# Experts of a macaron block: the second product from rounded parts and rests, three one-pass products in place of one float32 product

**Trace summary.** The page is one execution under the profiler, slowest core; times in us unless marked ns, Lnnn a source line. Parts: engine busy times, 40 slices in busy tenths (PEclk is TensorE's granted clock), DMA queues, the critical chain, the costliest instruction groups (busy, mean ns, idle before and its releaser), DMA issues.

```text
span 1362.8 us, 25046 instructions
## 1 busy us (share of the span) xinstructions
PE 1204.4 (88%) x6900; PEld 888.3 (65%) x6901; DVE 664.6 (49%) x2076; ACT 524.5 (38%) x1005; POOL 410.2 (30%) x328
## 2 busy tenths in 40 slices
PE   4553999999968999999999999999986399999997
PEld 4442999999954445555555546455443399999997
DVE  5673222222224876777777777867742422222221
ACT  4000222222212175566666566656653022222221
POOL 2777444444431010020303020120202334444444
PEclk9999999999988599999999999999988599999999
DMA  8736988888855935453435454454001588888885
GB/s 273 238 103 197 219 211 209 210 210 212 213 109 117 164 48 109 79 131 70 124 68 125 79 110 95 86 133 64 32 21 43 147 212 214 214 211 210 212 209 111
DMA packets 139880, 199.03 MB, mean 146 GB/s; under 512 B 18464, under 2 KB 77856, under 8 KB 139552
## 3 DMA queue, kind: packets, MB, share of 16 engines
q1 hardware_dynamic: 110320, 159.61, 45.8%
q0 software_dynamic: 27456, 36.46, 14.1%
q10 hardware_dynamic: 2032, 2.12, 0.9%
HBM read 136.13 MB, written 63.87 MB: 147 GB/s over the span
## 4 chain that ended last, share of the span: by engine, by line
PE 72%; DVE 8%; issue 6%; POOL 5%; ACT 5%; DMA 2%; ACTq 1%; SPq 0%; POOLq 0%; DVEq 0%
PE ps L592 19%; PE ps L603 18%; PE ps L830 7%; PE ps L866 7%; PE ps L886 6%; POOL xs_lists L454 4%; PE ps L731 4%; DVE mx L855 3%; PE ps L582 2%; ACT probs L873 2%; PE ps L932 2%; PE ps L738 2%; ACT scratch L717 1%; DVE stats L291 1%; PE ps L357 1%
## 5 line engine op out<-in xcount | busy, mean ns | idle before, releaser
L855 DVE TENSOR_REDUCE mx<-ps 128x1 f32<-128x512 f32 x512 | 333.1, 685 | 131.3 <-PE ps L830 129.7
L873 ACT ACTIVATE probs<-ps 128x512 f32<-128x512 f32 x512 | 293.5, 602 | 210.5 <-PE ps L866 203.1
L592 PE MATMUL ps<-xT,scratch 128*128 128x128 f32 x2304 | 283.4, 277 | 0.0
L603 PE MATMUL ps<-w2s,parts 128*128 x1152 | 272.2, 379 | 0.0
L592 PEld LDWEIGHTS ps<-xT,scratch 128*128 128x128 f32 x2304 | 271.6, 194 | 0.1
L635 DVE TENSOR_SCALAR attn<-ps,wrow 128x256 f32<-128x256 f32 x144 | 69.7, 484 | 408.6 <-PE ps L603 279.0
L830 PE MATMUL ps<-kst,qst 128*128 128x512 f32 x512 | 255.7, 513 | 8.8 <-DVE mx L855 6.4
L866 PE MATMUL ps<-qst,kst 128*128 128x512 f32 x512 | 217.0, 427 | 9.1 <-ACT probs L873 6.4
L603 PEld LDWEIGHTS ps<-w2s,parts 128*128 128x128 f32 x1152 | 208.1, 191 | 22.3
L621 ACT ACTIVATE parts<-ps 128x512 f32<-128x512 f32 x144 | 86.0, 597 | 208.8 <-PE ps L592 208.8
L325 POOL TENSOR_TENSOR rstd<-veps,mhalf 128x4 f32<-128x4 f32 x24 | 24.7, 1028 | 466.0 <-DVE veps L300 465.9
(11 more groups left out here) (147 smaller groups left out, 896.3 us busy)
## 6 DMA issues: line engine op xcount, KB each, us to landing
scratch<-in_L_ffn_W SPq DMA_DIRECT2D x144, 512.0 KB, 4.1
parts<-xs_lists SPq DMA_DIRECT2D x144, 130.0 KB, 2.5
qst<-qk_parts SPq DMA_DIRECT2D x96, 128.0 KB, 4.4
kst<-qk_parts SPq DMA_DIRECT2D x90, 128.0 KB, 5.9
qk_parts<-parts SPq DMA_DIRECT2D x28, 256.0 KB
qk_parts<-scratch SPq DMA_DIRECT2D x28, 256.0 KB
x<-in_L_attn_X SPq DMA_DIRECT2D x8, 512.0 KB, 4.5
w2s<-in_L_ffn_W SPq DMA_DIRECT2D x8, 512.0 KB, 6.2
```

What stands on the lines that cost most here:

```text
L592: mm = nc.tensor.matmul(ps[:, 2 + w, j * P:(j + 1) * P], w1_ring[:, (u + 3) % 4, c, j * P:(j + 1) * P], xsT[:, w, c * P:(c + 1) * P], star ...
L603: mm = nc.tensor.matmul(ps[:, 6 + w, 0:D], hidT[:, w, c * P:(c + 1) * P], w2s[:, ds(e, 1), c:c + 1, :].rearrange("p a b f -> p (a b f)"), ...
L855: nc.vector.tensor_reduce(mx[:, U % 2, col:col + 1], ps[:, max_bank(U, s), :], AXX, ALU.max).then_inc(s_red, 1)
L873: nc.scalar.activation(probs[:, (32 * U + s) % PSLOTS, :], ps[:, 4 + s % 2, :], ACT.Exp, scale=LOGIT_SCALE).then_inc(s_exp, 1)
```

**Old kernel.**

- median of 3 runs (lowest to highest): 1370.99 us (1363.15 to 1371.43)
- profiled execution, its span: 1364.65 us, 1362.8 us
- mean granted TensorE clock (1 is full): 0.962
- busy: TensorE, DVE, ScalarE, GpSimd: 1204.4, 664.6, 524.5, 410.2 us
- chain that ended last, by engine: TensorE 72%, DVE 8%, issue 6%, GpSimd 5%, ScalarE 5%, DMA 2%
- chain, first product, second product of the experts: 19%, 18% of the span
- from 1140 to 1330 us (experts, second time): TensorE busy, granted clock, DMA share: 190.00 of 190.00 us, 1.00, 0.86
- from 0 to 160 us (first routing, start of the experts): TensorE, DVE, GpSimd busy: 87.55, 83.07, 95.11 us

**Computes.**

```python
def _L0_ffn_ref(x, Wg, W1, W2):
    xt = x.reshape(B * T, D)
    probs = jax.nn.softmax(xt @ Wg, axis=-1)
    topw, topi = jax.lax.top_k(probs, 2)
    topw = topw / jnp.sum(topw, axis=-1, keepdims=True)
    combine = jnp.sum(jax.nn.one_hot(topi, E) * topw[..., None], axis=1)
    h = jax.nn.relu(jnp.einsum('nd,edf->enf', xt, W1))
    y = jnp.einsum('enf,efd->end', h, W2)
    return jnp.einsum('ne,end->nd', combine, y).reshape(x.shape)

x = x + 0.5 * _L0_ffn_ref(_layernorm(x), Wg, W1, W2)
x = x + _L0_attn_ref(_layernorm(x), W_qkv, b_qkv, W_out, b_out)
x = x + 0.5 * _L0_ffn_ref(_layernorm(x), Wg, W1, W2)
```

**Patch.** The float32 second product `hidT @ W2` becomes `hidT_h @ w2h + hidT_h @ w2l + hidT_l @ w2h`, all in the one-pass form (F32R), where `_h` is the value rounded to that form and `_l` what the rounding left. ScalarE's relu writes `hidT_h`, and DVE makes `hidT_l`. W2 is loaded through two raw buffers; in each batch of the first routing ScalarE rounds one expert's W2 and DVE subtracts. `w2l` shares its memory with K's stack of attention, so it is stored to DRAM at the start of the first experts and loaded back after the last scores of attention. Two thirds of the constant rows of K's stack are written after the first experts in place of the start. `w1_ring` and `part2` move to other memory.

```diff
+        w2_raw = scratch[:, 0:2 * FC * D].rearrange("p (r c d) -> p r c d", r=2, c=FC)
+        w2l = kst[:, 0:2].rearrange("p u g s -> p (u g s)").rearrange("p (e c d) -> p e c d", e=E, c=FC)
...
             def pe(eng):
                 eng.wait_ge(r.tabs, 1)
-                eng.wait_ge(s_w, 16 * E)
+                eng.wait_ge(s_w2l, E)
+                if q is x1:
+                    eng.wait_ge(s_w2back, 16)
...
                         for c in range(FC):
-                            mm = nc.tensor.matmul(ps[:, 6 + w, 0:D], hidT[:, w, c * P:(c + 1) * P],
-                                                  w2s[:, ds(e, 1), c:c + 1, :].rearrange("p a b f -> p (a b f)"),
-                                                  start=(c == 0), stop=(c == FC - 1))
+                            for n, (hT, w2x) in enumerate(((hidT_h, w2h), (hidT_h, w2l), (hidT_l, w2h))):
+                                mm = nc.tensor.matmul(ps[:, 6 + w, 0:D], hT[:, w, c * P:(c + 1) * P],
+                                                      w2x[:, ds(e, 1), c:c + 1, :].rearrange("p a b f -> p (a b f)"),
+                                                      start=(c == 0 and n == 0), stop=(c == FC - 1 and n == 2))
...
             def act(eng):
                 pads(eng, r, range(E // 2, E))
+                if q is x0:
+                    eng.wait_ge(s_w2l, E)
+                    eng.dma_start(w2l_dram[:], w2l.bitcast(F32)).then_inc(s_w2put, 16)
...
-                        nc.scalar.activation(hidT[:, w, :], ps[:, 2 + w, :], ACT.Relu).then_inc(q.relu, 1)
+                        nc.scalar.activation(hidT_h[:, w, :], ps[:, 2 + w, :], ACT.Relu).then_inc(q.relu, 1)
...
             def dve(eng):
                 def body(i, u):
+                    if live(i, 1):
+                        w = (u + 1) % 2
+                        ge(eng, q.relu, i)
+                        ge(eng, q.y, i - 2)
+                        nc.vector.scalar_tensor_tensor(hidT_l[:, w, :], ps[:, 2 + w, :], 0.0,
+                                                       hidT_h[:, w, :].bitcast(F32), ALU.max, ALU.subtract
+                                                       ).then_inc(q.low, 1)
...
+        def act_w2_high(eng, e):
+            eng.wait_ge(s_w[e % 2], 16 * (e // 2 + 1))
+            nc.scalar.copy(w2h[:, e], w2_raw[:, e % 2]).then_inc(s_w2h, 1)
+
+        def dve_w2_low(eng, e):
+            eng.wait_ge(s_w2h, e + 1)
+            nc.vector.tensor_tensor(w2l[:, e], w2_raw[:, e % 2], w2h[:, e].bitcast(F32), ALU.subtract
+                                    ).then_inc(s_w2l, 1)
...
             if ahead is not None:
                 dve_rows(eng, r0.norm, ahead, xnb(ahead),
                          (lambda: all_sent(eng, r0, ahead - 4)) if ahead >= 4 else None)
+            dve_w2_low(eng, g)
             if ahead is not None:
                 dve_route0_copy(eng, ahead)
...
             act_route(eng, r0, g)
+            act_w2_high(eng, g)
...
             for g in range(B):
                 if g >= 3:
                     rows_in(g)
-                eng.dma_start(w2s[:, g:g + 1], w2_rows[:, g:g + 1]).then_inc(s_w, 16)
+                if g >= 2:
+                    eng.wait_ge(s_w2l, g - 1)
+                eng.dma_start(w2_raw[:, g % 2], w2_rows[:, g]).then_inc(s_w[g % 2], 16)
                 residual(g)
...
             all_sent(eng, r1, B - 2)
+            eng.wait_ge(s_sc, 32 * NU)
+            eng.dma_start(w2l.bitcast(F32), w2l_dram[:]).then_inc(s_w2back, 16)
             sp_result(eng, B - 1)
...
+            eng.wait_ge(x0.y, TILES)
+            eng.wait_ge(s_w2put, 16)
+            act_k_ones(eng, 0, 2)
             act_first(eng)
```

More of the change, by code:

```diff
@@ L62, in macaron_kernel @@
     x1_tok = x1_dram.rearrange("(t p) d -> p t d", p=P)
+    w2l_dram = nc.dram_tensor("w2_low_parts", [P, E, FC, D], F32, kind="Internal").ap()
     qk_dram = nc.dram_tensor("qk_parts", [2, 2, 4, P, S], F32, kind="Internal").ap()
@@ L73, in macaron_kernel @@
         x = sb("x", [P, 3 * TPB, D])
-        scratch = sb("scratch", [P, TPB * (D + DX) + 4 * S])
-        w2s = sb("w2s", [P, E, FC, D])
+        scratch = sb("scratch", [P, TPB * (D + DX)])
+        part2 = sb("part2", [P, 4, S], F32R)
+        w2h = sb("w2h", [P, E, FC, D], F32R)
+        hidT_h = sb("hidT_h", [P, 2, F], F32R)
+        hidT_l = sb("hidT_l", [P, 2, F], F32R)
         kst = sb("kst", [P, 3, HU, S], F32R)
@@ L102, in macaron_kernel @@
         flat = parts[:].bitcast(F32)
-        w1_ring = scratch[:, 0:4 * DC * F].rearrange("p (r c f) -> p r c f", r=4, c=DC)
+        w2_raw = scratch[:, 0:2 * FC * D].rearrange("p (r c d) -> p r c d", r=2, c=FC)
+        w2l = kst[:, 0:2].rearrange("p u g s -> p (u g s)").rearrange("p (e c d) -> p e c d", e=E, c=FC)
         xn_n = scratch[:, 0:TPB * D].rearrange("p (i d) -> p i d", d=D)
         xn_r = scratch[:, TPB * D:TPB * (D + DX)].rearrange("p (i d) -> p i d", d=DX)
-        part2 = scratch[:, TPB * (D + DX):TPB * (D + DX) + 4 * S].rearrange("p (n s) -> p n s", n=4).bitcast(F32R)
         xn_p = flat[:, 0:TPB * DX].rearrange("p (i d) -> p i d", d=DX)
@@ L109, in macaron_kernel @@
         probs_flat = probs[:].rearrange("p r s -> p (r s)")
+        w1_ring = probs_flat[:, 0:4 * DC * F].rearrange("p (r c f) -> p r c f", r=4, c=DC)
         part_first = [probs_flat[:, n * 4 * S:(n + 1) * 4 * S].rearrange("p (n s) -> p n s", n=4).bitcast(F32R)
@@ L115, in macaron_kernel @@
         xs = flat[:, 0:4 * DX].rearrange("p (r d) -> p r d", r=4)
-        hidT = flat[:, 4 * DX:4 * DX + 2 * F].rearrange("p (r d) -> p r d", r=2)
         attn_flat = attn[:].rearrange("p a q n -> p (a q n)")
@@ L180, in macaron_kernel @@
         s_x1_put = [sem(f"x_copied_to_sum{n}") for n in range(3)]
-        s_w = sem("ffn_weights_loaded")
+        s_w = [sem(f"w2_loaded_{w}") for w in ("even", "odd")]
+        s_w2h = sem("w2_high_made")
+        s_w2l = sem("w2_low_made")
+        s_w2put = sem("w2_low_stored")
+        s_w2back = sem("w2_low_reloaded")
         s_wg = sem("gate_weights_loaded")
@@ L236, in __init__ @@
                 self.relu = sem(n + "_hidden_relu")
+                self.low = sem(n + "_hidden_low_made")
                 self.y = sem(n + "_y_made")
@@ L587, in body @@
                         ge(eng, q.xT, i)
-                        ge(eng, q.relu, i - 2)
+                        ge(eng, q.low, i - 2)
                         eng.wait_ge(q.w1[(u + 3) % 4], turns(i, u, 1))
@@ L599, in body @@
                         w = u % 2
-                        ge(eng, q.relu, i - 1)
+                        ge(eng, q.low, i - 1)
                         ge(eng, q.ysb, i - 3)
                         for c in range(FC):
-                            mm = nc.tensor.matmul(ps[:, 6 + w, 0:D], hidT[:, w, c * P:(c + 1) * P],
-                                                  w2s[:, ds(e, 1), c:c + 1, :].rearrange("p a b f -> p (a b f)"),
-                                                  start=(c == 0), stop=(c == FC - 1))
+                            for n, (hT, w2x) in enumerate(((hidT_h, w2h), (hidT_h, w2l), (hidT_l, w2h))):
+                                mm = nc.tensor.matmul(ps[:, 6 + w, 0:D], hT[:, w, c * P:(c + 1) * P],
+                                                      w2x[:, ds(e, 1), c:c + 1, :].rearrange("p a b f -> p (a b f)"),
+                                                      start=(c == 0 and n == 0), stop=(c == FC - 1 and n == 2))
                         mm.then_inc(q.y, 1)
@@ L1307, in dve_route0_copy, with act_k_ones @@
             dve_norm_copy(eng, r0.norm, g)
+        def act_k_ones(eng, first, last):
+            for par in range(2):
+                row = 64 * par + 3 * DH
+                nc.scalar.copy(
+                    kst[:, first:last].rearrange("p u (g r) s -> p r (u g) s", r=2)[:, par],
+                    ident[:, row:row + 1].unsqueeze(2).broadcast_to([P, (last - first) * PAIRS, S])).then_inc(s_kones, 1)
+        def act_w2_high(eng, e):
[5 more added lines that the diff above has]
+                                    ).then_inc(s_w2l, 1)
         def dve_route0(eng, g):
@@ L1396, in _ @@
             eng.wait_ge(s_qzero, 1)
-            eng.wait_ge(s_kones, 2)
+            eng.wait_ge(s_kones, 4)
             sp_first(eng)
@@ L1455, in _ @@
             eng.wait_ge(s_const, 3)
[L1456 to L1460, removed]
+            act_k_ones(eng, 2, 3)
             for g in range(2):
```

**Outcome.** Run time went up by 0.93%.

The changed kernel takes 1376.77 us (median of 7 runs, 1375.03 to 1384.92); the kernel before took 1367.21 us in the same comparison. The ratio is 1.0093, with a 95% interval of 1.0074 to 1.0112: slower by 0.9%. The forecast of a faster kernel was wrong, though 1376.77 lies within its range.

The account below looks back on a forecast made before the run. The prediction took TensorE to bound both expert stages. From 1371 us it took 50 for the loops and added 25 for the routing and 4 for the store: 1350 us; it expected 1348, range 1318 to 1380.

Parts of the forecast that it names:

- What bounds the loop: Both expert stages: TensorE sets the 3.74 us turn with no idle time; the second product takes 1.72 us of it.
- The price of a one-pass matmul: Second product of the experts: 107 ns per 256-column matmul, twelve make 1.29 us, so a turn falls to 3.31 us.
- I allow 3.35 to 3.45 us a turn, a gain of 42 to 56 us.: Expert loops: nearly full DMA engines let only part of the 62 us gain be seen; 50 us entered the sum.
- The routing: First routing: SyncE's wait for the subtraction delays x, stalling DVE about 5 us in each of five batches, 25 us.
- The subtraction itself: First routing: DVE's subtraction fits into the 2.13 us in which DVE waits for the transposes.
- The store: Start of the first experts: storing the 4 MB of rests against the first tiles' loads costs some 4 us.
- The reload and K's constant rows: Reloading the rests in attention's tail and writing K's constant rows after the first experts cost about nothing.
- The strongest way to a slower kernel: Expert loops: matmuls at about 145 ns, no gain, 29 us of routing and store stay: 1400 us; any slower kernel 0.15.

**Why the prediction was wrong.**

The main cause of the outcome: the change makes both expert stages together 26 us faster and makes all that lies ahead of the first one 44 us slower. Of these 44 us, 30 are a stall in the first routing, where SyncE holds back the load of x until DVE has made W2's rests; 3 are left of the longer routing when that stall is gone; and 11 are the 4 MB store of the rests, which holds up SyncE's next loads. With x issued ahead of that wait, and nothing else altered, the routing ended 29.9 us earlier and the kernel took 1347.42 us, 1.1% under the kernel before; with the store and reload left out as well, 1340.89 us, 1.9% under it. So the three products didn't make it slower, and the new work of the engines did by 3 us at most: it was what stood ahead of the loads in SyncE's queue.

**What bounds the loop.** The prediction read that TensorE sets a turn of 3.74 us and that the second product is 1.72 us of it. This was right for the kernel before: in its chain from 180 to 400 us TensorE has 97%. With the float32 product put back and all else of the change kept, the turn was 3.73 us again and the two expert stages took 26.5 us longer than in the changed kernel (the whole kernel took 1413.87 us), so the product's gain is real.

**The price of a one-pass matmul** was estimated as half of a float32 record, 107 ns. It is 120 ns, and 200 ns for the first of a tile, at a granted clock of 1.00; a turn came to 3.43 or 3.44 us and not 3.31. The estimate needn't have been made: in the attention stage of before, one-pass matmuls of 512 columns stood 0.23 to 0.24 us apart where TensorE was not waiting, at a granted clock of 1.00, half of which is 115 to 120 ns:

```profile
600.68 0.39 PE L866 MATMUL ps<-qst,kst 128*128 128x512 f32 x1
...
600.91 0.40 PE L830 MATMUL ps<-kst,qst 128*128 128x512 f32 x1
...
601.15 0.40 PE L866 MATMUL ps<-qst,kst 128*128 128x512 f32 x1
```

That W2's address, computed per tile, costs the 13 ns was ruled out: with the address fixed the spacing stayed at 0.12 us. The Trainium skill, in "TensorE: Matmul & The Clock Gate", section "Back-to-back issue gap", gives 262 cycles at 2.4 GHz for 256 columns alone, 109 ns; the trace shows 120, and the measurement decides. In "FP8 and Floating Point Precision", section "TensorE Precision Notes", it counts four passes for true float32; here a float32 matmul of 256 columns took 430 ns (1.72 us over four chunks), 3.6 times the 120 ns, so the trace comes near the four and not quite to it.

**"I allow 3.35 to 3.45 us a turn, a gain of 42 to 56 us."** A steady turn of 3.43 us lies in this band by luck: the allowance was for full DMA engines, and what filled it was the dearer matmul. The DMA share from 240 to 330 us was 0.91, and TensorE was busy for 90.00 of the 90.00 us. In the mean a turn was 3.46 and 3.47 us, and TensorE saved 37.6 us in both stages. What the prediction didn't have is that another engine already followed close behind TensorE: the scatter-adds into the sum. Each waits for the landing of the one two tiles before it. One took 5.2 us from issue to landing (median of the first experts), and in the trace the next but one started 1.38 us after such a landing; half of these 6.6 us is 3.3 us a tile, which is an estimate. With less work for TensorE they went at 3.41 us a tile. At 3.73 us a tile they kept up (1.6% of the chain from 180 to 400 us); at 3.44 they fall behind (27.8% of the same stretch) and set the end of the stages. Of the 37.6 us that TensorE saved, 11.9 went into longer drains (the time from the last transpose to the stage's end). How near this limit is was shown by leaving out a third of the one-pass matmuls: 69 us less of TensorE's work shortened the stages by only 12.6 us. This is the term that was most mis-sized: 50 us forecast, 26 measured.

**The routing.** The mechanism was forecast rightly, link by link: SyncE waits for the subtraction, x stands third in the queue, DVE needs it at once, in five batches. The subtraction itself fits under the transposes, as forecast, and with x moved ahead of the wait the routing is only 3.4 us longer than before. The size was off: 6.3 to 7.7 us a batch in place of 5, and 33 us for the whole routing in place of 25 (30 by the stall, 3 by the rest). The profile's page of before had a landing of 4.5 us for x on its own; behind two more transfers of 512 KB it took 6.9 us in the median.

**The store** was priced at 4 us, for its traffic against the first tiles' loads. It cost 11 us by another way: SyncE stood 13.16 us in the issue of a 128 KB load, and the pads and the first tile waited behind that. Without the store the issue took 2.29 us, and from the end of the routing to the first transpose it took 21.3 us in place of 32.3. The Trainium skill, in "DMA: Bandwidth & Descriptors", section "Issuing engines are not separate DMA queues", says that transfers started by different engines run on the same 16 DMA engines; the trace agrees as far as it goes, with 13.16 us of hold-up on one engine's queue beside a store of 13.5 us from another's. Why the issue itself is held, the traces don't show. The reload and K's constant rows cost nothing, as forecast: the wait ahead of the second experts is 16.2 us against 16.3, and ScalarE writes the rows in 7.11 us from 420.91 us, before the last scatter-add is out at 431.25.

**The strongest way to a slower kernel** was given as matmuls at 145 ns with no gain from the product, 1400 us. That isn't what happened: the product gained. The kernel got slower because three terms that the prediction had were each off in the same direction, in the traces by 24 us (experts), 8 us (routing) and 7 us (start of the experts); attention, 2 us shorter, gave a little back.

**What to carry to other kernels.**

When a loop's bounding engine is made faster, ask which other engine's own pace comes next, and read that pace before counting the gain: a chain in which each transfer waits for the one two tiles before can go no faster than one in half the time from a transfer's start to the start of the one that waits for it (landing and the next issue), however idle its engine looks. A wait put into a queue that issues many things holds back all that stands behind it; put the loads that the next step needs ahead of the wait. The price of an operation is best taken from rows of the same form elsewhere in the same trace, and not derived from another form.

**What the runs showed of the hardware.**

- Issuing a DMA on SyncE's queue can take as long as a large transfer from another queue still runs: 13.16 us for a 128 KB load beside the 4 MB store (12.78 us with x issued earlier), 1.39 to 2.29 us for the same load without it.
- One-pass pairs of weight load and matmul of 256 columns stand 0.12 us apart at a granted clock of 1.00, with a computed address and with a fixed one alike; the float32 records of the same width in the kernel with the product put back stand 0.215 us apart.
- A scatter-add of 128 rows of 1 KB took 5.0 to 5.3 us from issue to landing in the median in nearly all kernels, whether TensorE's turn was 3.73 or 3.44 us; two such chains side by side went at 3.41 us a tile at best.
